# Attention heads in pairs: four score products on two row groups, one maximum for both, and q and k groups spread over the phase

### Which function is being tuned?

```python
def _L0_attn_a_ref(x, w_in, b_in, w_out, b_out):     # x is layer-normed, (16, 256, 128)
    ...
    scale = 1.0 / math.sqrt(d // h)                    # h = 16 heads of 8
    x_proj = (x @ w_in.T + b_in).reshape(b, l, h, -1)
    q, k, v = jnp.split(x_proj, 3, axis=-1)
    att = jnp.einsum('blhd,bmhd->blmh', q, k) * scale
    att = jax.nn.softmax(att, axis=2)
    opt = jnp.einsum('blmh,blhd->blhd', att, v).reshape(b, l, d)
    return opt @ w_out.T + b_out
...
x = x + _L0_attn_a_ref(_layernorm(x, axis=-1), ...)
x = x + _L0_ffn_ref(_layernorm(x, axis=-1), ...)
x = x + _L0_attn_b_ref(_layernorm(x, axis=-1), ...)   # the selective scan
x = x + _L0_ffn_ref(_layernorm(x, axis=-1), ...)
```

### What does the change do?

The score banks become two tensors of two banks each. A round is now two neighbouring heads: four products that alternate between two row groups, one into each bank of the tensor, and one maximum over 128x1024 for both. Rounds begin in every second slot, and the exponentials of the two heads take one slot each. Without a scan the rounds alternate between the two tensors; with a scan all rounds use the first tensor and the scan the two banks of the second. Before phase 9 the q and k groups are made in slots 1, 4, 8 and 12 instead of 1 to 4, all in one bank, and v no longer waits for the last group.

```diff
     SCALE = float(DH) ** -0.5
     assert D == P and T == 2 and FC == 4 and E == 8 and N == 16
     HALVES = 16
-    ROUNDS = H
+    ROUNDS = H // 2
     K = 2
     GROUPS = {1: (4, 4, 4, 4), 2: (6, 4, 2, 2, 2)}
     group_of = {ly: [(g, q) for g, n in enumerate(sizes) for q in range(n)] for ly, sizes in GROUPS.items()}
...
 
 
         hb = [bank("h_bank0"), bank("h_bank1")]
-        sc = [bank(f"sc_bank{n}") for n in range(4)]
+        score = [ctx.enter_context(nc.psum_tensor(f"score_banks{n}", [P, 1024], F32)) for n in range(2)]
+        sums = [score[1][:, 0:512], score[1][:, 512:1024]]
         ma = bank("mix_bank")
         mp = bank("prep_bank")
 
...
 
         def round_of(half, later=0):
 
-            return half - ROUND_HALF - later
+            k = half - ROUND_HALF - later
+            return k // 2 if k % 2 == 0 else None
+
+        def exp_of(half):
+
+            k = half - ROUND_HALF - 1
+            return k // 2, k % 2
 
         def round_bank(b, r):
 
-            return r % 4 if b < SCAN_FIRST else r % 2
+            return r % 2 if b < SCAN_FIRST else 0
+
+        def alone(b):
+
+            return b < SCAN_FIRST
+
+        def qk_groups(b, half):
+
+            return [g for g in range(HG) if half == ((1, 4, 8, 12)[g] if alone(b) else 1 + g)]
 
         attn_dve = Parts(Progress(sem("attn_ln_dve"), ["st0", "stats0", "stats1", "xn0", "xn"]),
-                         Progress(sem("attn_qk_dve"), [f"qk{g}" for g in range(HG)] + ["v"]),
+                         Progress(sem("attn_qk_dve"), [f"qk{g}" for g in range(HG)]),
+                         Progress(sem("attn_v_dve"), ["v"]),
                          Progress(sem("attn_max_dve"), [f"max{r}" for r in rounds]),
                          Progress(sem("attn_sum_dve"), ["rz", "attsum", "o"]),
                          Progress(sem("attn_out_dve"), ["x1"]))
...
             i = users.index((b, r))
             return users[i - 1] if i else None
 
-        def qk_bank(g):
-
-            return (ma, mp)[g % 2]
+        def qk_bank(b, g):
+
+            return ma if alone(b) else (ma, mp)[g % 2]
 
         def by_expert(t, ly, g):
 
...
             def attn_qk(b, g):
 
                 act.wait_ge(*attn_pe.at(f"qk{g}", b))
-                wait_latest(act, (attn_pe, f"score{HG * g + HG - 1}", b - 1))
+                wait_latest(act, (attn_pe, f"score{2 * g + 1}", b - 1))
                 if g == 0:
                     act.wait_ge(c_dve, 5)
                 for n in range(2):
-                    last = act.activation(qk[:, g, n, :], qk_bank(g)[:, n * L:(n + 1) * L], ACT.Identity, bias=bqk_m[:, g, n:n + 1],
+                    last = act.activation(qk[:, g, n, :], qk_bank(b, g)[:, n * L:(n + 1) * L], ACT.Identity, bias=bqk_m[:, g, n:n + 1],
                                           scale=copy_rows[:, LOW_COPY[n]:LOW_COPY[n] + 1])
                 last.then_inc(*attn_act.done(f"qk{g}"))
 
-            def attn_exp(b, r):
-
-                act.wait_ge(*attn_dve.at(f"max{r}", b))
-                s = sc[round_bank(b, r)]
+            def attn_exp(b, r, h):
+
+                if h == 0:
+                    act.wait_ge(*attn_dve.at(f"max{r}", b))
+                s, head = score[round_bank(b, r)], 2 * r + h
                 for c in range(T):
-                    last = act.activation(s[:, c * L:(c + 1) * L], s[:, c * L:(c + 1) * L], ACT.Exp, bias=nmx_b[:, b % 2, c, r:r + 1],
-                                          accum_out=Z_b[:, b % 2, c, r:r + 1])
-                last.then_inc(*attn_act.done(f"exp{r}"))
+                    o = h * 512 + c * L
+                    last = act.activation(s[:, o:o + L], s[:, o:o + L], ACT.Exp, bias=nmx_b[:, b % 2, c, head:head + 1],
+                                          accum_out=Z_b[:, b % 2, c, head:head + 1])
+                if h == 1:
+                    last.then_inc(*attn_act.done(f"exp{r}"))
 
             def attn_oT(b):
                 act.wait_ge(*attn_pe.at("oT", b))
...
             def attn_max(b, r):
 
                 dve.wait_ge(*attn_pe.at(f"score{r}", b))
-                dve.tensor_reduce(nmx_b[:, b % 2, :, r], sc[round_bank(b, r)][:].rearrange("p (c m) -> p c m", c=T), AX.X, ALU.max,
+                dve.tensor_reduce(nmx_b[:, b % 2, :, 2 * r:2 * r + 2].rearrange("p c h -> p h c"),
+                                  score[round_bank(b, r)][:].rearrange("p (h c m) -> p h c m", h=2, c=T), AX.X, ALU.max,
                                   negate=True).then_inc(*attn_dve.done(f"max{r}"))
 
             def attn_out(b):
...
                 elif n - 1 in front:
                     pe.wait_ge(*scan_act.at("R", front[n - 1]))
                 elif n - 1 in head:
-                    pe.wait_ge(*attn_dve.at("qk2", head[n - 1]))
+                    pe.wait_ge(*attn_dve.at("qk3", head[n - 1]))
 
             def mp_free(n):
 
...
             def attn_qk(n, b, g):
                 if g == 0:
                     pe.wait_ge(*attn_act.at("xnT", b))
+                elif alone(b):
+                    pe.wait_ge(*attn_dve.at(f"qk{g - 1}", b))
                 elif g == 1:
                     mp_free(n)
                 else:
                     pe.wait_ge(*attn_dve.at(f"qk{g - 2}", b))
                 for w in range(2):
-                    last = pe.matmul(qk_bank(g)[:, w * L:(w + 1) * L], wqk_s[:, g, w, :], a_xnT[:], start=True, stop=True)
+                    last = pe.matmul(qk_bank(b, g)[:, w * L:(w + 1) * L], wqk_s[:, g, w, :], a_xnT[:], start=True, stop=True)
                 last.then_inc(*attn_pe.done(f"qk{g}"))
 
-            def attn_v(b):
-                pe.wait_ge(*attn_dve.at(f"qk{HG - 1}", b))
+            def attn_v(n, b):
+                if alone(b):
+                    pe.wait_ge(*attn_act.at("xnT", b))
+                    mp_free(n)
+                else:
+                    pe.wait_ge(*attn_dve.at(f"qk{HG - 1}", b))
                 token_products(mp, a_xnT, wv_s, attn_pe, "v")
 
             def attn_score(n, b, r):
 
-                g, j = r // HG, r % HG
+                g, j = r // 2, 2 * (r % 2)
                 if j == 0:
                     pe.wait_ge(*attn_dve.at(f"qk{g}", b))
                 if user_before(b, r):
                     before, last = user_before(b, r)
                     pe.wait_ge(*attn_act.at(f"exp{last}", before))
-                rows = slice(32 * j, 32 * j + 3 * DH)
                 for c in range(T):
-                    last = pe.matmul(sc[round_bank(b, r)][:, c * L:(c + 1) * L], qk[rows, g, 0, c * P:(c + 1) * P], qk[rows, g, 1, :],
-                                     start=True, stop=True)
+                    for h in range(2):
+                        o = h * 512 + c * L
+                        rows = slice(32 * (j + h), 32 * (j + h) + 3 * DH)
+                        last = pe.matmul(score[round_bank(b, r)][:, o:o + L], qk[rows, g, 0, c * P:(c + 1) * P], qk[rows, g, 1, :],
+                                         start=True, stop=True)
                 last.then_inc(*attn_pe.done(f"score{r}"))
 
             def attn_oT(n, b):
...
                 elif b:
                     pe.wait_ge(*scan_dve.at(f"X{k + CHUNKS - 2}", b - 1))
                 else:
-                    before, last = bank_users[2 + k][-1]
+                    before, last = bank_users[1][-1]
                     pe.wait_ge(*attn_act.at(f"exp{last}", before))
                 products = [(upto, Pw[:, c, s])]
                 if c == 1:
                     products += [(ones, Pw[:, 0, s])]
                 for m, (w, v) in enumerate(products):
-                    last = pe.matmul(sc[2 + k % 2][:], w[:], v, start=(m == 0), stop=(m == len(products) - 1))
+                    last = pe.matmul(sums[k % 2], w[:], v, start=(m == 0), stop=(m == len(products) - 1))
                 last.then_inc(*scan_pe.done(f"S{k}"))
 
             def scan_yT(n, b):
...
```

More of the change, by code:

```diff
@@ L287, in moe_hybrid_kernel @@
         rounds = range(ROUNDS)
-        GROUP_HALVES = range(1, 1 + HG)
         V_HALF = 5
@@ L310, in moe_hybrid_kernel @@
                          Progress(sem("attn_out_act"), ["oT"]))
-        attn_pe = Parts(Progress(sem("attn_qk_pe"), ["xnT"] + [f"qk{g}" for g in range(HG)] + ["v"]),
+        attn_pe = Parts(Progress(sem("attn_qk_pe"), ["xnT"] + [f"qk{g}" for g in range(HG)]),
+                        Progress(sem("attn_v_pe"), ["v"]),
                         Progress(sem("attn_score_pe"), [f"score{r}" for r in rounds]),
@@ L428, in run @@
                 phase(n)
-        bank_users = [[(b, r) for b in range(NSEQ) for r in rounds if round_bank(b, r) == n] for n in range(4)]
+        bank_users = [[(b, r) for b in range(NSEQ) for r in rounds if round_bank(b, r) == n] for n in range(2)]
         def user_before(b, r):
@@ L790, in phase @@
                         attn_xnT(a)
-                    if half in GROUP_HALVES and a is not None:
-                        attn_qk(a, half - 1)
+                    for g in qk_groups(a, half) if a is not None else []:
```

(27 more changed lines are left out.)

### Where does the old version spend its time?

One profiled execution on the slowest core, in us unless ns is written; L12 is line 12 of the kernel. 1 busy time (PEld: TensorE's weight loads), 2 busy tenths in 40 slices (PEclk: granted clock), 3 DMA queues, 4 the chain that ended last, 5 costly groups with the idle time before them and its releaser, 6 DMA issues.

```text
span 1353.0 us, 18748 instructions
## 1 busy us (share of the span) xinstructions
PE 1040.6 (77%) x5203; PEld 748.7 (55%) x5203; DVE 892.4 (66%) x2958; ACT 724.2 (54%) x2042; POOL 635.0 (47%) x683
## 2 busy tenths in 40 slices
PE   3778789978999878898975577868986987774763
PEld 2445468746766534466652255646763774553662
DVE  3656766686878878687888974756575777662312
ACT  3777677677877757677753333445443444331110
POOL 3200220034445447553547877545567758546512
PEclk8555569955999865798977687979998997885977
DMA  9100235422334010233402154455454653544773
GB/s 259 53 0 1 78 93 179 130 86 69 106 114 128 11 59 31 65 121 98 133 7 80 38 161 139 131 150 161 144 157 140 198 173 117 165 143 131 232 215 109
DMA packets 105703, 155.79 MB, mean 115 GB/s; under 512 B 10016, under 2 KB 75680, under 8 KB 105472
## 3 DMA queue, kind: packets, MB, share of 16 engines
q1 hardware_dynamic: 92720, 134.31, 32.4%
q0 software_dynamic: 8528, 18.19, 4.2%
q10 hardware_dynamic: 4352, 2.10, 0.5%
HBM read 129.52 MB, written 29.23 MB: 117 GB/s over the span
## 4 chain that ended last, share of the span: by engine, by line
PE 46%; DVE 23%; POOL 9%; ACT 9%; issue 8%; DMA 4%; SPq 1%; POOLq 0%; DVEq 0%; ACTq 0%
PE sc_bank L1301 10%; PE h_bank L1364 9%; PE h_bank L1373 9%; DVE Pw L954 6%; PE sc_bank L1242 5%; ACT sc_bank L711 4%; PE mix_bank L1225 3%; DVE nmx_b L899 3%; DVE rings L965 3%; PE prep_bank L1225 3%; POOL xg L621 2%; POOL gbuf L634 2%; ACT qk L702 2%; PE prep_bank L1209 2%; POOL rings L573 2%
## 5 line engine op out<-in xcount | busy, mean ns | idle before, releaser
L573 POOL TENSOR_TENSOR rings<-Rs_b,Abc 128x512 f32<-128x512 f32 x128 | 163.0, 1276 | 263.2 <-DVE Pw L954 261.3
L711 ACT ACTIVATE sc_bank<-sc_bank,nmx_b 128x256 f32<-128x256 f32 x512 | 228.0, 447 | 63.2 <-DVE nmx_b L899 62.5
L1301 PE MATMUL sc_bank<-Pw,upto 128*128 128x512 f32 x256 | 170.4, 753 | 114.6 <-DVE Pw L954 114.3
L776 ACT ACTIVATE hid<-h_bank 128x512 f32<-128x512 f32 x191 | 112.6, 597 | 238.5 <-PE h_bank L1364 238.3
L1364 PE MATMUL h_bank<-xT,wring 128*128 128x128 f32 x1528 | 215.8, 299 | 14.8 <-DVE xT L1081 14.0
L1364 PEld LDWEIGHTS h_bank<-xT,wring 128*128 128x128 f32 x1528 | 199.1, 209 | 39.1 <-DVE xT L1081 24.4
L899 DVE TENSOR_REDUCE nmx_b<-sc_bank 128x2 f32<-128x512 f32 x256 | 173.0, 684 | 58.3 <-PE sc_bank L1242 56.9
L1373 PE MATMUL h_bank<-wring,hid 128*128 128x128 f32 x1528 | 199.3, 285 | 10.3 <-ACT hid L776 10.3
L1373 PEld LDWEIGHTS h_bank<-wring,hid 128*128 128x128 f32 x1528 | 187.9, 199 | 15.0 <-ACT hid L776 12.7
L954 DVE SCALAR_TENSOR_TENSOR Pw<-rings,bc_b,du_b 128x128 f32<-128x128 f32 x512 | 178.2, 409 | 1.0 <-PE sc_bank L1301 0.5
L634 POOL DMA_INDIRECT gbuf<-yg,pos x128 | 123.4, 964 | 104.6 <-DMA yg<-eos 60.6
(11 more groups left out here) (165 smaller groups left out, 1478.3 us busy)
## 6 DMA issues: line engine op xcount, KB each, us to landing
wring<-wcat SPq DMA_DIRECT2D x191, 512.0 KB, 4.3
stage<-xg SPq DMA_DIRECT2D x41, 256.0 KB, 4.7
yg<-eos SPq DMA_DIRECT2D x41, 256.0 KB, 5.7
wcat<-in_w SPq DMA_DIRECT2D x16, 256.0 KB, 5.3
X<-in_x SPq DMA_DIRECT2D x16, 128.0 KB, 5.6
xg<-xnb,pos POOLq DMA_INDIRECT x128
gbuf<-yg,pos POOLq DMA_INDIRECT x128, 2.5
out<-X ACTq DMA_DIRECT2D x16, 128.0 KB
```

What stands on the lines that cost most here:

```text
L573: pool.tensor_tensor(exp_slot(k).rearrange("p (n d) -> p n d", d=D), Rs[:, c].unsqueeze(1).broadcast_to([P, 4, D]), Abc[:, s].rearrange("p ...
L711: last = act.activation(s[:, c * L:(c + 1) * L], s[:, c * L:(c + 1) * L], ACT.Exp, bias=nmx_b[:, b % 2, c, r:r + 1], accum_out=Z_b[:, b % ...
L776: act.activation(hid[:, b % 2], hb[b % 2][:], ACT.Relu).then_inc(*run_act.done(f"h{b}", r))
L1301: last = pe.matmul(sc[2 + k % 2][:], w[:], v, start=(m == 0), stop=(m == len(products) - 1))
```

### How fast was the old version?

| | us |
|---|---|
| median of 3 runs | 1356.15 (1355.83 to 1356.57) |
| profiled execution | 1354.74, span 1353.0, mean granted clock 0.804 |
| PE busy | 1040.6 (77%) |
| PE weight loads busy | 748.7 (55%) |
| DVE busy | 892.4 (66%) |
| ACT busy | 724.2 (54%) |
| POOL busy | 635.0 (47%) |

### What did the forecast say?

Ahead of the scan, PE's q and k chain, then ACT's exponentials, set the pace; under it PE and DVE were busiest. 1356 - 17 - 3 - 2 = 1334 us, stated as 1337 us because the lock step was likelier underrated; range 1316 to 1360.

### Faster or slower?

Slower: a run takes 3.9% more time than it did.

| | before | after |
|---|---|---|
| median, us | 1356.36 (10 runs) | 1411.59 (10 runs) |
| ratio | | 1.039, 95% interval 1.036 to 1.043 |
| span of the profiled execution, us | 1353.0 | 1408.3 |
| PE busy, us | 1040.6 | 992.3 |
| DVE busy, us | 892.4 | 874.9 |

The account below looks back on a forecast made before the run.

Parts of the forecast that it names:

- The four products overlap: Attention scores: four products in turn on two row groups take PE 0.9 us a pair instead of 1.44, 4 us a phase.
- One maximum for two: Attention scores on DVE: two maxima of 0.69 us become one of about 1.25 us, saving 1 us a phase.
- 20 us gained ahead of the scan: Attention phases before the scan: about 17 us gained in six phases and 3 us in the three that follow.
- the spread would let ACT run while PE makes the next group: Ahead of the scan: spread q and k groups let ACT run exponentials meanwhile, so phases near ACT's 20 us plus start and end.
- a phase was to go from 26.5 to 23.5 us: Six attention phases ahead of the scan: each shortens from 26.5 to 23.5 us, about 17 us in all.
- Under the scan nearly even, a gain of 2 us: Seven heads, 290 to 620 us: 4 us of PE saved per phase nearly offset by waits on the shared bank pair.
- the way to the slower side: Under the scan 56 pairs each stall PE, DVE, ACT 0.7 us more: 39 us against 22 saved, 1373 us; slower 0.16.
- the 56.8 us: Under the scan: PE taken as already idle this long ahead of the scores, 14.0 us of it put down to ACT.
- Past the attention nothing changes: After attention, past 700 us: no change in time.

### Why was the prediction wrong?

The forecast was 1337 us, 19 us faster; measured were 1411.59 us against 1356.36 us, 3.9% slower.

**The main cause** is where a bank is released. Under the scan all heads share one pair of score banks, and the second head's exponentials, which free it, stand in the same slot as the next pair's scores. ACT comes to them only after its own scan steps of that slot, so PE waits, and ACT in turn waits for what PE has queued behind the scores (its idle time ahead of the expert activations grew from 21.3 to 37.2 us). PE's wait for the exponentials ahead of the scores grew from 4.0 to 91.1 us in phases 9 to 14, and these phases from 324.4 to 370.1 us. With both exponentials one slot earlier, and all else of the change kept, the wait was 23.4 us, the phases took 313.7 us and the kernel 1341.8 us, 1.0% faster than before the change. And the kernel before, with nothing changed but exponentials one slot later under the scan, took 1449.3 us, 6.9% slower. With single heads under the scan and all else of the change kept the kernel took 1357.9 us.

**The four products overlap: right.** The forecast took 0.9 us for four products in turn on two row groups instead of 1.44 us. The trace has four in 0.79 us where two on one row group took 0.79 us. Over the whole span the score products went from 145.3 to 85.0 us of PE, 0.47 us for a pair against the 0.5 forecast. The Trainium skill, TensorEngine Tiling (Array Packing), section Tiling Modes, says that different tiles can load weights and multiply in parallel; the 0.79 us agree.

**One maximum for two: right.** About 1.25 us were forecast for it; it took 1.22 us, where two took 0.69 us each.

**20 us gained ahead of the scan: wrong.** The stretch from phase 1 to phase 9 went from 252.1 to 250.5 us. The step that failed is that the spread would let ACT run while PE makes the next group. In ACT's program the eviction of the group stands ahead of the slot's exponentials, so ACT stood idle until the group's products were done: 31.6 us in this stretch, where it had been 25.7 us. Three of the four groups of a phase hold the chain for their own passage through PE, ACT and DVE: 2.0, 1.03 and 0.88 us. Packed, one group's eviction hides under the next group's products. With the groups packed again in slots 1 to 4 on two banks, and the pairs kept, that idle time was 18.3 us and the stretch took 238.4 us: the pairs gave 13.7 us, and the spread, with its single bank and the new place of v, took 12.1 us of them. The gain was also oversized without the spread: a phase was to go from 26.5 to 23.5 us, but it took 28.2 us in the undisturbed phases before, and 25.6 to 26.9 us in the first four with pairs and packed groups. (And six phases at 3 us are 18 us, not 17.)

**Under the scan nearly even, a gain of 2 us: wrong.** This is the step that turned the sign. That the release falls into the slot that needs it was named, and the way to the slower side had it at 0.7 us more for a pair and 1373 us in all. The stall was treated as a small toll on each pair against 4 us of PE work saved per phase. Shown instead: PE waited 91.1 us for 48 pairs, 1.9 us each, and its idle time of all kinds grew from 41.1 to 105.5 us, 1.3 us for a pair. That is 64.4 us more; the score products gave back 26.8 us and PE's other products took 8.1 us more, and so the stretch lost 45.7 us. A row was misread besides: the 56.8 us taken as idle time of PE ahead of the scores are that of the weight loads alone, 40.1 us of it with no wait that the profile shows; the products themselves waited 4.0 us for ACT. In phases 9 to 14 PE was idle for 41.1 us in all. So there was less idle time for the new stall to hide in than the prediction took.

How much of the gain with earlier exponentials comes from the saved score work stays open. These phases took 10.7 us less than before the change, but PE's other products also took 10.3 us less, at a granted clock of 0.82 instead of 0.80, while the 28.6 us saved on scores came back as 28.2 us more idle time of PE. No run separates the two.

**Past the attention nothing changes: right.** The last 642 us before and the last 643 us after hold the same work, 452 and 454 us of PE.

### What carries over to other kernels?

When engines run through a common order of slots, note for each buffer the slot that frees it and the slot that fills it again. Here one slot between them let the engines run apart, and none made them take turns, with pairs (370.1 against 313.7 us) and with single heads (407.6 against 324.4 us). Joining two small units into one halves the number of buffers in turn, so move the release earlier in the same change. And before spreading a chain that passes through several engines in order, ask what each stage will hide under: packed, each link hid under the next one's, and the spread with its single bank cost 12 us here.

### What did the hardware show that was not expected?

Four score products, alternating between two row groups and two banks, took 0.79 us, the same as two products that follow each other on one row group. The Trainium skill, TensorEngine Tiling (Array Packing), section Restrictions and Gotchas, says that different row tiles cannot use the same PSUM bank at the same time; here each head has a bank of its own, and no run here tries the other case.

The granted clock reads 0.53 from 44 to 150 us in the changed kernel (first line), and reads 0.85 in the same stretch of the kernel with the earlier exponentials (second line), whose program is the same up to there:

```profile
44.00:150.00 106.00, 69.99 (x248) 47.52 (x249) 64.84 (x160) 77.78 (x296) 9.68 (x7) 0.53 0.00 1
```

```profile
44.00:150.00 106.00, 69.41 (x247) 47.01 (x248) 64.37 (x160) 78.05 (x295) 9.46 (x7) 0.85 0.00 1
```

Yet the products for q and k took 676 ns on average in both, a group took 2.02 to 2.09 us in both chains, and phases 1 to 8 took 250.5 and 249.0 us. In the kernel before they took 674 ns in this stretch, where its clock reads 0.50, the lower of the two levels (1.2 GHz). So 0.53 fits both by the products' own durations. The second reading can't be taken at its word; why it reads so was not settled. In phases 9 to 14 the durations do go with the clock: the scan's first products of each sum took 803 ns on average before, at a mean clock of 0.80. They were longer at the lower readings, 846 ns in the changed kernel (0.78) and 837 ns in the kernel before with exponentials one slot later (0.75), and shorter at the higher one, 761 ns with exponentials one slot earlier (0.82).
